# Handing the experts' sum over to the next layer's attention: six parts early, two per batch, and spare products moved

### Which function is being tuned?

```python
def _L0_ffn_ref(x, Wg, W1, b1, W2, b2):
    ...
    G, I = jax.lax.top_k(S, k)
    ex = xt[I]
    hid = jax.nn.gelu(jnp.einsum('ekh,ehf->ekf', ex, W1) + b1[:, None, :], approximate=False)
    out = (jnp.einsum('ekf,efh->ekh', hid, W2) + b2[:, None, :]) * G[..., None]
    new_x = jnp.zeros_like(xt).at[I.reshape(-1)].add(out.reshape(-1, h))
    return new_x.reshape(b, l, h)
...
x = x + gb * _L0_ffn_ref(h, L0_ffn_Wg, L0_ffn_W1, L0_ffn_b1, L0_ffn_W2, L0_ffn_b2)
...
h = _layernorm(x, axis=-1) * (1 + ca) + sa
x = x + ga * _L1_attn_ref(h, L1_attn_W_qkv, L1_attn_b_qkv, L1_attn_W_out, L1_attn_b_out)
```

### What was edited?

VectorE no longer adds part 6 into y. It multiplies y, then with parts 0 to 5, by the gate and adds it into x once GpSimd has issued its last scatter (a one-column memset behind it signals this). Part 6 is added to the last part per batch, ahead of the gate. Ten spare products wait for the same signal; before, eight ran without a wait. GpSimd runs the power for batches 0 and 1 ahead of the key masks. The transfer of layer 1's second expert weights (2 MB) moves to where the second half of the first weights is loaded, behind the last x_experts.

```diff
+        sent = sb("sent", [P, 1])
...
@@ SyncE, layer 1, before batch 4's h2 goes out
                         sp.dma_start(w1[1][:, 4:8, :], a["L1_ffn_W1"][4:8].rearrange("e d f -> d e f")).then_inc(s_w1b_in, 16)
+                        sp.dma_start(w2[1][:], a["L1_ffn_W2"].rearrange("e (c p) d -> p e c d", p=P)
+                                     ).then_inc(s_w2_in[1], 16)
...
-                    sp.wait_ge(s_part_ready, E - 2)
+                    sp.wait_ge(s_part_ready, E - 3)
                     sp.dma_start(w1[1][:, 0:4, :], a["L1_ffn_W1"][0:4].rearrange("e d f -> d e f")).then_inc(s_w1_in[1], 16)
-                    sp.dma_start(w2[1][:], a["L1_ffn_W2"].rearrange("e (c p) d -> p e c d", p=P)
-                                 ).then_inc(s_w2_in[1], 16)
...
@@ GpSimd, x_experts(b)
+                pool.wait_ge(s_part_in[E - 2], 16)
                 pool.wait_ge(s_y_in[b], 16)
                 pool.wait_ge(s_x_most, 1)
                 gb = mod_b[0][:, b:b + 1, GB, :].to_broadcast([P, TB, D])
+                link(g.tensor_tensor(batch_tiles(y_last, b), batch_tiles(y_last, b), batch_tiles(part[E - 2], b), ALU.add))
                 link(g.tensor_tensor(batch_tiles(y_last, b), batch_tiles(y_last, b), gb, ALU.mult))
...
+            g.memset(sent[:], 0.0).then_inc(s_scat_sent, 1)
             for st in range(B + 6):
                 if FIRST <= st + 1 < B:
                     x_experts(st + 1)
+                if st < FIRST:
+                    pow_(2 * B + st)
                 if 0 <= st - 1 < B:
                     km_(st - 1)
                 if 0 <= st - 4 < B:
                     h2_(1, st - 4)
-                if 0 <= st < B:
+                if FIRST <= st < B:
                     pow_(2 * B + st)
...
@@ TensorE
             search(0)
             experts(0)
-            keep_warm(8, bank[0])
+            pe.wait_ge(s_scat_sent, 1)
+            keep_warm(10, bank[0])
...
@@ VectorE, x_experts(l, b)
+                if l == 0:
+                    dve.wait_ge(s_part_in[E - 2], 16)
+                    link(g.tensor_tensor(batch_tiles(y_last, b), batch_tiles(y_last, b), batch_tiles(part[E - 2], b),
+                                         ALU.add))
...
@@ VectorE, x_most(l)
                 if l == 1:
                     dve.wait_ge(s_part_in[0], 32)
+                else:
+                    dve.wait_ge(s_scat_sent, 1)
...
@@ VectorE, experts(l)
-                if l == 0:
-                    add_part(l, E - 2)
                 x_most(l)
```

More of the change, by code:

```diff
@@ L224, in adaln_moe_kernel @@
         s_scat = [sem(f"s_scat{e}") for e in range(E)]
+        s_scat_sent = sem("s_scat_sent")
         s_x_most = sem("s_x_most")
```

### What did one profiled run look like?

One profiled execution on the slowest core, in us unless ns is written; L12 is line 12 of the kernel. 1 busy time (PEld: TensorE's weight loads), 2 busy tenths in 40 slices (PEclk: granted clock), 3 DMA queues, 4 the chain that ended last, 5 costly groups with the idle time before them and its releaser, 6 DMA issues.

```text
span 467.2 us, 6604 instructions
## 1 busy us (share of the span) xinstructions
PE 292.3 (63%) x2065; PEld 229.1 (49%) x2065; DVE 289.1 (62%) x1109; ACT 139.4 (30%) x277; POOL 225.3 (48%) x331
## 2 busy tenths in 40 slices
PE   3777841046999979405888888876201179999300
PEld 1567620034687657203677777775100058887200
DVE  3588777776254333565589999874577873542263
ACT  2656400020433523001655555541100004323100
POOL 3255544007767787724626554312130066777721
PEclk9989955557999989955799999985555579999955
DMA  4466689501114445779900001300000001111162
GB/s 144 141 210 247 234 294 329 184 28 35 48 43 136 141 131 139 214 197 295 377 5 24 25 24 29 109 25 22 22 1 0 1 21 36 39 42 41 46 189 79
DMA packets 40504, 50.75 MB, mean 109 GB/s; under 512 B 3811, under 2 KB 23862, under 8 KB 40470
## 3 DMA queue, kind: packets, MB, share of 16 engines
q1 hardware_dynamic: 36886, 43.61, 29.6%
q0 software_dynamic: 3584, 6.73, 4.7%
HBM read 29.89 MB, written 20.43 MB: 108 GB/s over the span
## 4 chain that ended last, share of the span: by engine, by line
DVE 30%; POOL 28%; issue 20%; PE 14%; DMA 4%; ACT 2%; SPq 0%; DVEq 0%; POOLq 0%; ACTq 0%
POOL arena L617 11%; POOL y_rows L633 9%; DVE junk L1391 6%; PE psum L873 4%; POOL y_rank L633 4%; DVE row_max L1576 3%; DVE z L1230 2%; PE psum L1148 2%; POOL rstd L475 2%; DVE prob L1585 2%; DMA mod_b<-mod_rows 2%; DMA y<-y_rank 1%; PE psum L981 1%; DVE fails L1399 1%; PE psum L1118 1%
## 5 line engine op out<-in xcount | busy, mean ns | idle before, releaser
L617 POOL DMA_INDIRECT arena<-h_rows,row_idx x56 | 61.2, 1093 | 83.1 <-DVE row_idx L1468 67.8
L1043 PE MATMUL psum<-w,arena 128*128 128x128 f32 (+1 forms) x448 | 55.5, 281 | 2.8 <-ACT arena L768 2.8
L768 ACT ACTIVATE arena<-psum,vec_cols 128x512 f32<-128x512 f32 (+1 forms) x64 | 38.2, 603 | 62.1 <-PE psum L1026 61.3
L1043 PEld LDWEIGHTS psum<-w,arena 128*128 128x128 f32 (+1 forms) x448 | 51.8, 186 | 5.7 <-issue 4.5
L1026 PE MATMUL psum<-xgT,w 128*128 128x512 f32 (+1 forms) x128 | 50.8, 543 | 1.3 <-ACT xgT L762 0.8
L475 POOL TENSOR_TENSOR rstd<-var_eps,minus_half 128x2 f32<-128x2 f32 x32 | 22.7, 708 | 57.9 <-DVE var_eps L1222 57.9
L633 POOL DMA_INDIRECT y_rows<-o_e,row_idx x32 | 41.1, 1284 | 9.8 <-issue 9.8
L981 PE MATMUL psum<-count,same 128*128 128x3 bf16 x30 | 5.6, 187 | 48.9 <-DVE junk L1391 48.9
L1026 PEld LDWEIGHTS psum<-xgT,w 128*128 128x128 f32 x128 | 24.6, 203 | 19.3 <-issue 16.4
L1148 PE MATMUL psum<-v_grp,arena 128*128 128x36 f32 x256 | 31.6, 282 | 0.3 <-ACT arena L830 0.3
L1148 PEld LDWEIGHTS psum<-v_grp,arena 128*128 128x128 f32 x256 | 31.5, 201 | 0.5 <-issue 0.5
(11 more groups left out here) (233 smaller groups left out, 682.7 us busy)
## 6 DMA issues: line engine op xcount, KB each, us to landing
y_rows<-zeros SPq DMA_DIRECT2D x8, 1024.0 KB, 4.7
mod_b<-mod_rows SPq DMA_DIRECT2D x2, 1536.0 KB, 10.8
h_rows<-h SPq DMA_DIRECT2D x24, 128.0 KB, 1.9
w<-in_L_ffn_W SPq DMA_DIRECT2D x1, 2048.0 KB, 11.0
w<-in_L_ffn_W SPq DMA_DIRECT2D x2, 1024.0 KB, 6.5
y_rank<-zeros SPq DMA_DIRECT2D x2, 1024.0 KB, 9.8
h_rows<-zeros SPq DMA_DIRECT2D x2, 1024.0 KB, 11.0
x<-in_L_attn_x SPq DMA_DIRECT2D x4, 256.0 KB, 4.1
```

The costliest lines, as they stand in the source:

```text
L617: g.indirect_dma_start(out=xg[0:m, e % LOOK, j, :], out_offset=None, in_=h_dram[l], in_offset=bass.IndirectOffsetOnAxis(ap=row_idx[0:m, e, ...
L768: g.activation(hid[:, (e + 1) % 2, c, 0:w], hid_bank[(FC * u + c) % 3][:, 0:w], fn, bias=vec_cols[:, k:k + 1]).then_inc(s_hid_ready, 1)
L1043: ins = g.matmul(o, hid[:, e % 2, c, j * P:j * P + m], w2[l][:, e, c, :], start=(c == 0), stop=(c == FC - 1))
```

### How fast was the old version?

| | us |
|---|---|
| time, median of 3 runs | 469.74 (469.5 to 469.75) |
| the profiled execution's own time | 468.96 |
| its span | 467.2 |
| VectorE busy | 289.1 (62%) |
| TensorE busy, products | 292.3 (63%) |
| GpSimd busy | 225.3 (48%) |
| granted TensorE clock, mean of the span | 0.801 of full |
| granted clock, 195 to 205 us / 205 to 220 us | 0.57 / 0.50 |
| granted clock, 220 to 235 us / 235 to 247 us | 0.77 / 1.00 |
| chain of waits in the span: VectorE / GpSimd / TensorE | 30% / 28% / 14% |

### Did it help?

The kernel now needs 1.1% less time.

The changed kernel takes 465.14 us (median of 11 runs, 461.45 to 469.13) where the kernel before takes 469.52 in the same session (11 runs, 467.96 to 471.72). The ratio is 0.9893, 95% interval 0.9865 to 0.9921, so about 5 us are gone. (The ratio leaves disturbed executions out, so it is not exactly the quotient of the two medians.) The profiled execution took 463.3 us, its span is 461.6.

A forecast was written before the change was run, and what follows sets the result against it. The prediction took GpSimd's last scatters (until 202.16 us) and VectorE's seven-part sum, holding the first batch until 211.52, to set the pace at the hand-over. Terms: 3.9 + 3 - 0.5 = 6.4 us, so 463.4 us; range 461 to 466.2.

The forecast's parts named there:

- VectorE's start: At the hand-over to local attention: without the 2.3 us addition on the path, the first batch begins about 3.9 us earlier.
- The clock: TensorE at the first batches: ten later spare products bring full clock, shortening batch 0's products and batch 1's values, about 3 us.
- GpSimd's extra addition and the reordered power: GpSimd in the local attention's batches: these two together give back about 0.5 us of the gain.
- The second weights' transfer: Layer 1's second expert weights: their transfer leaves a stretch where nothing waits for it and lands long before use.
- Ten products wholly at half clock: Strongest way to slower: spare products take 13.3 us, 202.6 to 215.9, delaying transposes; about 471 us; slower had chance 0.06.

### Why was the prediction right in direction and range, and which term was mis-sized?

The main cause of the gain, by the traces, is VectorE's earlier start. In the kernel before, VectorE waited until expert 6's part had landed (204.54 us), added it in 2.3 us, and only then put the sum into x in 4.65 us. In the changed kernel it begins those 4.65 us when the last scatter has been sent (202.23). With this part of the change alone (the sum's part, which includes the later transfer of the second weights), spare products and powers as before, the third batch of the local attention was reached 3.62 us earlier; with the whole change, 5.44 us earlier. Places are measured here from the end of each kernel's own last scatter to the start of row_max, VectorE's reduction of a batch's scores. The spare products' move brought 1.56 us of the rest; made alone in the kernel before, it brought 1.52 us. The powers' order makes the remaining 0.26 us, in one pair of profiles. The lead of 5.44 us at that batch was 5.87 us at the eighth batch and 5.46 us at the end of the program. These amounts come from single profiles. By the timed ratios the sum's part alone brought 1.7 us (interval 0.2 to 3.2), the spare products alone 0.9 us (-0.5 to 2.3) and the whole change 5.0 us (3.7 to 6.3), so the times by themselves do not show that VectorE's start is the larger part.

Step by step:

- **VectorE's start, 3.9 us: right.** The first batch began 4.5 us earlier relative to the last scatter (9.36 to 4.86 us), its extra addition cost 0.42 us, and z, the normalised x that TensorE transposes first, began 4.04 us earlier (12.17 to 8.13 us). With this part alone 3.62 us reached the third batch.
- **The clock, "about 3 us" from moving the spare products: this is the term that was mis-sized. It brought 1.56 us in the traces.** For batch 0 the mechanism was as said: the first transposes, keys, values and scores ran at 2.4 GHz. Putting the spare products back alone returned batch 0 to 1.2 GHz and made the first row_max 1.49 us later. Batch 0's spare product, keys, values and scores became 0.68, 0.94, 0.92 and 0.81 us shorter, 3.35 us together, but less than half of that reached the row_max. First, batch 0's value products fell from 2.08 to 1.16 us, but the scores behind them also need GpSimd's key masks (1.9 us), and TensorE now stood 0.84 us waiting for those. Second, batch 1's value products were counted as fast and took 2.08 us, for the clock had fallen again by 222 us, after a stretch in which TensorE worked in pieces of about 1 us between waits. Third, the ten products ended 0.75 us after z was ready (z at 210.75, transposes at 211.50); in the profile with GpSimd's powers in the old order they took 8.10 us instead of 9.48, TensorE waited for z and the first row_max came 0.43 us earlier.
- **GpSimd's extra addition and the reordered power give back 0.5 us: nothing of it was seen.** Before batch 0's key masks GpSimd still waited 0.20 us for the keys, and from the third batch's row_max to the eighth's the changed kernel took 58.02 us against 58.45, with an addition more per batch. The reordered power was worth 0.26 us in one pair of profiles and 0.04 us in the other (from the first to the third row_max), though without it TensorE waits 0.27 us for batch 1's z.
- **The second weights' transfer: right.** It was issued at 284.88 us and no wait for it appears. Between 220 and 235 us the queues moved 156 GB/s instead of 337. The transfer was never moved by itself: all six profiles with the sum's part, which includes it, take 58.00 to 58.05 us from the third to the eighth row_max, the two without it 58.36 and 58.45, and which of the two edits brings these 0.3 to 0.45 us is open.
- **Ten products wholly at half clock, to 471 us: did not happen, and the path for it exists.** They took 9.48 us, for the clock rose near 207.8. With 16 products they took 13.15 us, the first row_max came 4.29 us later, the clock fell behind them, and the kernel was 3.9 us slower than with ten by the timed ratios.

So 3.9 + 3 - 0.5 = 6.4 us should have read 3.62 + 1.56 + 0.26 = 5.44 us by the traces. The predicted 463.4 us stands against the profiled execution's 463.3 and the median 465.14; the range of 461 to 466.2 holds both. That it all but equals the profiled execution is luck: the gain between the two profiled executions was 5.7 us and by the timed ratio 5.0 us, not 6.4.

What stays open: the timed distance between the changed kernel and the one with the spare products put back is 0.0057 of 469.5 us, or 2.7 us, against 1.5 us in the profiles, with intervals that touch. Whether other executions gain more from the products than the profiled ones was not settled; if they do, the term of 3 us was less far off and VectorE's term smaller than the traces say. Nor was it tried to let VectorE's two full-width instructions start before the last scatter is sent. There is little room for it as the kernel stands: the first batch also needs the last expert's part, and in two of the six profiles with the early start VectorE already waited 0.20 and 0.26 us for its first piece.

### What carries over to other kernels?

When a faster clock shortens several products of a chain, follow the chain: where the next step also needs another engine's work, shortening a product is worth only as much as it used to end later than that work. In these profiles spare products before a hand-over were worth most when they ended just before the real work came: ended 4.2 us early, they left batch 0's keys and values at half clock, and six too many cost 4.3 us at once. And compare profiles by distance from an event just ahead of the change, as what lies upstream moved by up to 2.7 us from profile to profile here.

### What did the runs show of the hardware?

**A scatter that starts during a VectorE addition waits for it.** GpSimd's indirect DMA instructions for these scatters mostly take 0.97 us, but each one that started while a full-width VectorE addition (two fp32 inputs in SBUF, 2.29 us) was running took 2.0 to 3.0 us. From the changed kernel's timeline:

```profile
197.02 0.96 POOL L637 DMA_INDIRECT y_rows<-o_e,row_idx  x1 [0.31 <-issue]
197.61 2.29 DVE L1340 TENSOR_TENSOR y<-y,w 128x2048 f32<-128x2048 f32 x1 [2.03 <-DMA w<-y_rows]
198.29 2.46 POOL L637 DMA_INDIRECT y_rows<-o_e,row_idx  x1 [0.30 <-issue]
```

The scatter at 198.29 ended at 200.75, 0.85 us after the addition. The one at 197.02 was already under way when the addition began and took its usual 0.96 us. So it is in all eight profiles: the 40 scatters that started during such an addition ended 0.83 to 0.86 us after it, and the 27 already under way took 0.96 or 0.97 us. The Trainium skill, "SBUF — State Buffer", section "Who interferes with whom", says that a VectorE instruction with two SBUF inputs contends with a GpSimd instruction that reads SBUF. The scatter reads its rows and their indices from SBUF, and the trace agrees (0.97 against 2.46 us). The same section says that a probe saw no stall of DMA by tensor_tensor; here the issuing instruction was stalled, and the measurement decides.

**The clock changes at different places in different executions.** Ten spare products behind the last scatter took 9.48, 9.47, 8.40 and 8.10 us in four profiles. In the last batch of the local attention one group of products took 1.87 us in six profiles and 3.47 in two, and in those two the way from this batch's row_max to the router was 2.3 to 2.4 us longer than in the changed kernel. The nine runs of the changed kernel that enter the ratio spread over 4.9 us (461.45 to 466.31). The Trainium skill, "TensorE: Matmul & The Clock Gate", section "What's actually happening", says that the activity monitor runs free and does not restart with the kernel, so that the place of the change varies from run to run. The four durations agree in that the place varies; what sets it no run here shows, nor that it makes up the whole spread of the times.
